# An LSTM step with a scanned cell, a split tanh and 48-column recurrent products, in a kernel of two recurrences

### What is the reference?

```python
def step(carry, xw_t):                     # LSTM, 128 steps, batch 8, width 128
    prev_h, prev_c = carry
    a = xw_t + prev_h @ Wh                 # xw_t = x_t @ Wx + b, Wh is 128 x 512
    i = jax.nn.sigmoid(a[:, :Hd])
    f = jax.nn.sigmoid(a[:, Hd:2 * Hd])
    o = jax.nn.sigmoid(a[:, 2 * Hd:3 * Hd])
    g = jnp.tanh(a[:, 3 * Hd:])
    next_c = f * prev_c + i * g
    next_h = o * jnp.tanh(next_c)
    return (next_h, next_c), next_h

h_next = jnp.tanh(h @ Wh + xw_t)           # RNN of layer 0, 128 steps, 16 steps ahead
y = rmsnorm(r * state, ln_w) @ Wo          # attention; state is a decayed running sum of k * v
out = routed + conv(x, 4 taps)             # output layer
```

### Which lines change?

The hidden parts are stored 48 columns wide, with 40 columns of zeros, and each recurrent product writes 48 columns, so that it adds zero to the columns of the five following places. The candidate gate gets a bank of its own; its products (but one) come after those of the other three gates, and ScalarE takes the tanh of the three gates and that of the candidate in two instructions. The cell is formed by one scan over triples (0, f, 1) and (g, g, (1 + f) c / 2). The cell's tanh now stands ahead of the RNN's, and the RNN product waits for the candidate's tanh. The output stage and the last normalisation lose their GpSimd work: VectorE does it, with a fused multiply-add for each tap, and the last normalisation's reciprocal root is formed from four columns with Newton steps in place of Ln and Exp over the whole tile. The input products stay in f32.

```diff
+WIDE = 6
...
-        hp = sb("hp", [128, 2, 2, B], F16)
-        gt = sb("gt", [128, 2, 5, B])
-        vv = sb("vv", [128, 2, B])
+        hp = sb("hp", [128, 2, 2, WIDE * B], F16)
+        ga = sb("gate_factors", [128, 2, 3, B, 3])
+        gb = sb("gate_terms", [128, 2, B, 3])
+        cells = sb("cells", [128, 3 * B])
+        half_c = sb("half_cell", [128, B])
...
-        def cell(c):
-
-            return PS[:, LB[c % 2], G4 * CHB:G4 * CHB + B]
+
+        def cell(t):
+
+            c, s = divmod(t, CH)
+            if c < 2 or s >= CH - 2:
+                return cells[:, :]
+            return PS[:, (c + 1) % 2, 4 * CHB:4 * CHB + 3 * B]
...
+        def candidate(c):
+
+            if c == 0:
+                return PS[:, LB[0], IFO:IFO + CHB]
+            return PS[:, 6 if c == 1 else c % 2, CHB:2 * CHB]
...
         def preload_bias(eng, c):
+
+            n = IFO if c else G4 * CHB
             eng.wait_ge(r_x2, c + 1)
             if c >= 2:
+                eng.wait_ge(l_ifo, (c - 1) * CH)
+            eng.matmul(PS[:, LB[c % 2], 0:n], bL3[0:BR, :], w("gate_rows")[0:BR, 0:n], start=True, stop=False,
+                       skip_group_check=True)
...
         def preload_gate(eng, c, g):
-            eng.matmul(gates(c).rearrange("p (s g b) -> p s g b", g=G4, b=B)[:, :, g, :],
-                       WxLs[:, g * 128:(g + 1) * 128],
+            if g == G4 - 1:
+                into = candidate(c).rearrange("p (s b) -> p s b", b=B)
+            else:
+                into = PS[:, LB[c % 2], 0:IFO].rearrange("p (s g b) -> p s g b", g=G4 - 1, b=B)[:, :, g, :]
+            eng.matmul(into, WxLs[:, g * 128:(g + 1) * 128],
...
         def lstm_step(eng, t):
             c, s = divmod(t, CH)
 
-            def into(g):
-                return gates(c)[:, (s * G4 + g) * B:(s * G4 + g + 1) * B]
+            def into(g, wide=1):
+                if g == G4 - 1:
+                    bank, at = (LB[0], IFO + s * B) if c == 0 else (6 if c == 1 else c % 2, CHB + s * B)
+                else:
+                    bank, at = LB[c % 2], (s * (G4 - 1) + g) * B
+                return PS[:, bank, at:at + wide * B]
+
+            def recur(g, i, part):
+                return eng.matmul(into(g, WIDE), Wh3[:, i, g * 128:(g + 1) * 128], hp[:, (t - 1) % 2, part, :],
+                                  start=False, stop=True, skip_group_check=True)
 
             if t == 0:
                 for g in range(G4):
                     mm = eng.matmul(into(g), WhLs[:, g * 128:(g + 1) * 128], H0[:, :], start=False,
                                     stop=True, skip_group_check=True)
-            else:
-
-                for part, ready, weights in ((0, l_hi, (0, 1, 2)), (1, l_lo, (0, 1))):
-                    eng.wait_ge(ready, t)
-                    for i in weights:
-                        for g in range(G4):
-                            mm = eng.matmul(into(g), Wh3[:, i, g * 128:(g + 1) * 128],
-                                            hp[:, (t - 1) % 2, part, :], start=False, stop=True,
-                                            skip_group_check=True)
+                    if g >= G4 - 2:
+                        mm.then_inc((l_mm, l_gmm)[g - (G4 - 2)], 1)
+                return
+            eng.wait_ge(l_hi, t)
+            for i in range(3):
+                for g in range(G4 - 1):
+                    recur(g, i, 0)
+            if c:
+                eng.wait_ge(r_h, min((c + LAG) * CH + s, T))
+            recur(G4 - 1, 0, 0)
+            eng.wait_ge(l_lo, t)
+            for i in range(2):
+                for g in range(G4 - 1):
+                    mm = recur(g, i, 1)
             mm.then_inc(l_mm, 1)
+            recur(G4 - 1, 1, 0)
+            recur(G4 - 1, 2, 0)
+            recur(G4 - 1, 0, 1)
+            recur(G4 - 1, 1, 1).then_inc(l_gmm, 1)
...
-            elif t == 17:
-                eng.wait_ge(k_var, cb + 1)
-                eng.preload_act_table_set("natural_log_exp_and_others")
-                eng.activation(sd[:, :], PS[:, 7, :], ACT.Ln, bias=eps[:, 0:1]).then_inc(k_rstd, 1)
-                eng.wait_ge(k_rstd, 2 * cb + 1)
-                eng.activation(sd[:, :], sd[:, :], ACT.Exp, scale=-0.5).then_inc(k_rstd, 1)
-                eng.preload_act_table_set("exp_and_others")
+            elif t == 16:
+                eng.wait_ge(k_newton, 2)
+                eng.activation(rs4[:, :], lf4[:, :], ACT.Exp, scale=-0.5 * LN2 / 2 ** 23, bias=eps[:, 1:2])\
+                   .then_inc(k_guess, 1)
...
+            elif k == 17:
+                if p == 0:
+                    eng.wait_ge(v_pad, 1)
+                eng.wait_ge(t_vv, p + 1)
+                src, by = tap(0)
+                conv(1, eng.tensor_scalar(cva[i][:, :], src, by, w("fcb"), ALU.mult, ALU.add))
+                src, by = tap(1)
+                conv(2, eng.scalar_tensor_tensor(cva[i][:, :], src, by, cva[i][:, :], ALU.mult, ALU.add))
+            elif k == 18:
+                src, by = tap(2)
+                conv(3, eng.scalar_tensor_tensor(cva[i][:, :], src, by, cva[i][:, :], ALU.mult, ALU.add))
+            elif k == 27:
+                src, by = tap(3)
+                conv(4, eng.scalar_tensor_tensor(cva[i][:, :], src, by, cva[i][:, :], ALU.mult, ALU.add))
+                conv(5, eng.tensor_tensor(cva[i][:, :], cva[i][:, :], x3[:, S], ALU.add))
...
                         if c < NCH:
+                            if c > LAG:
+                                eng.wait_ge(l_g, t + 1)
                             rnn_step(eng, c * CH + s)
+                        if s == CH - 2 and c + 1 < NCH:
+                            preload_rnn(eng, c + 1)
                         if c <= NCH:
                             if s == 0:
                                 ternary(eng, c - 1)
                             elif s == 1:
                                 preload_bias(eng, c - 1)
-                            elif s <= G4 + 1:
+                            elif s < G4 + 1:
                                 preload_gate(eng, c - 1, s - 2)
-                        if s == CH - 2 and c + 1 < NCH:
-                            preload_rnn(eng, c + 1)
+                            elif s == CH - 2:
+                                preload_candidate_bias(eng, c - 1, t)
+                            elif s == CH - 1:
+                                preload_gate(eng, c - 1, G4 - 1)
...
-                        eng.wait_ge(l_mm, t + 1)
+                        if c == LAG:
+                            eng.wait_ge(l_gmm, t + 1)
+                        else:
+                            eng.wait_ge(l_mm, t + 1)
                         if t >= 2:
                             eng.wait_ge(l_h, t - 1)
-                        eng.activation(gt[:, t % 2, 0:G4, :],
-                                       PS[:, LB[c % 2], s * G4 * B:(s + 1) * G4 * B]
+                        eng.activation(ga[:, t % 2, :, :, 1],
+                                       PS[:, LB[c % 2], s * 3 * B:(s + 1) * 3 * B]
                                        .rearrange("p (g b) -> p g b", b=B), ACT.Tanh, scale=1.0 / LIFT)\
-                           .then_inc(l_g, 1)
+                           .then_inc(l_ifo, 1)
+                        eng.wait_ge(l_gmm, t + 1)
+                        eng.activation(gb[:, t % 2, :, 0:2],
+                                       candidate(c - LAG)[:, s * B:(s + 1) * B].unsqueeze(2).to_broadcast([128, B, 2]),
+                                       ACT.Tanh, scale=1.0 / LIFT).then_inc(l_g, 1)
+                        eng.wait_ge(l_r, t + 1)
+                        eng.activation(tc[:, :], cell(t).rearrange("p (b k) -> p b k", k=3)[:, :, 2], ACT.Tanh,
+                                       scale=0.5).then_inc(l_t, 1)
                         if c < NCH:
                             rnn_tanh(eng, c * CH + s)
...
-                        eng.wait_ge(l_cp, t + 1)
-                        eng.activation(tc[:, :], cell(c), ACT.Tanh, scale=0.5).then_inc(l_t, 1)
                         last_act(eng, t)
...
-                eng.memset(gt[:, 0, 4, :], 0.0).then_inc(l_c, 1)
+                eng.memset(half_c[:, :], 0.0).then_inc(l_c, 1)
+                eng.wait_ge(pads, 11)
                 for c in range(LAG, NCH + LAG):
                     for s in range(CH):
                         t = (c - LAG) * CH + s
-                        cur, nxt = gt[:, t % 2, :, :], gt[:, (t + 1) % 2, :, :]
-
-                        eng.wait_ge(l_g, t + 1)
+                        factors, terms = ga[:, t % 2, :, :, :], gb[:, t % 2, :, :]
+
+                        eng.wait_ge(l_ifo, t + 1)
                         eng.wait_ge(l_c, t + 1)
-                        eng.scalar_tensor_tensor(vv[:, :, :], cur[:, 0:2, :], 1.0, cur[:, 3:5, :],
+                        eng.scalar_tensor_tensor(terms[:, :, 2], factors[:, 1, :, 1], 1.0, half_c[:, :],
                                                  ALU.add, ALU.mult).then_inc(l_v, 1)
                         eng.wait_ge(l_v, t + 1)
-
```

(130 more changed lines are left out.)

61 lines of the change are left out of this document (20 added, 41 removed).

### Where does the old version spend its time?

One profiled execution on the slowest core, in us unless ns is written; L12 is line 12 of the kernel. 1 busy time (PEld: TensorE's weight loads), 2 busy tenths in 40 slices (PEclk: granted clock), 3 DMA queues, 4 the chain that ended last, 5 costly groups with the idle time before them and its releaser, 6 DMA issues. The chain is left out here.

```text
span 752.7 us, 15323 instructions
## 1 busy us (share of the span) xinstructions
PE 622.2 (83%) x5434; PEld 495.1 (66%) x5434; DVE 588.0 (78%) x1544; ACT 453.5 (60%) x1124; POOL 426.8 (57%) x362
## 2 busy tenths in 40 slices
PE   6999688598886988769778879989999999898664
PEld 4333355386654866548658778878888888787553
DVE  4432989999999999999899995446666676767666
ACT  2525798988989899899788872343333333333221
POOL 0650699979999799999988990010220303030223
PEclk9999799979998999989889996555555555555555
DMA  9102134402344033330223310000000000000000
GB/s 368 57 0 77 42 112 147 113 15 98 112 120 112 17 98 119 113 111 25 90 83 100 112 57 1 3 2 2 1 7 2 6 3 4 2 6 2 5 6 7
DMA packets 21419, 44.34 MB, mean 59 GB/s; under 512 B 2400, under 2 KB 3552, under 8 KB 20960
## 3 DMA queue, kind: packets, MB, share of 16 engines
q1 hardware_dynamic: 21344, 43.37, 17.9%
HBM read 42.31 MB, written 1.05 MB: 58 GB/s over the span
## 5 line engine op out<-in xcount | busy, mean ns | idle before, releaser
L1208 PE MATMUL PS<-cf,hC 128*128 128x128 f32 x1024 | 144.8, 288 | 27.1 <-DVE hC L1392 14.8
L1208 PEld LDWEIGHTS PS<-cf,hC 128*128 128x128 f32 x1024 | 123.5, 149 | 50.0 <-POOL hC L1365 20.4
L1145 PE MATMUL PS<-hp,Wh 128*128 128x8 f16 x2540 | 92.8, 170 | 30.2 <-DVE hp L1864 28.5
L1145 PEld LDWEIGHTS PS<-hp,Wh 128*128 128x128 bf16 x2540 | 85.4, 106 | 47.7 <-DVE hp L1864 44.6
L1828 ACT ACTIVATE gt<-PS 128x32 f32<-128x32 f32 x128 | 25.2, 197 | 143.5 <-PE PS L1145 135.7
L1365 POOL TENSOR_TENSOR hC<-p,Crow 128x1024 f32<-128x1024 f32 x43 | 101.7, 2368 | 15.2 <-DVE p L1405 11.0
L1335 POOL TENSOR_TENSOR mid<-dtu,Brow 128x1024 f32<-128x1024 f32 x43 | 103.0, 2397 | 7.2 <-DVE dtu L600 5.6
L1405 DVE TENSOR_TENSOR_SCAN p<-PS,mid 128x1024 f32<-128x1024 f32 x44 | 99.9, 2278 | 3.2 <-POOL mid L1335 1.5
L1405 DVE TENSOR_TENSOR_SCAN p<-mid,PS 128x1024 f32<-128x1024 f32 x42 | 95.2, 2272 | 2.6 <-PE PS L1237 1.5
L1287 ACT ACTIVATE PS<-dt,Aneg 128x512 f32<-128x512 f32 x130 | 84.2, 681 | 9.0 <-DVE p L1405 4.2
L1302 ACT ACTIVATE p<-dtuT,p 128x256 f32<-128x256 f32 x190 | 82.2, 498 | 2.2 <-PE PS L1231 2.1
(11 more groups left out here) (332 smaller groups left out, 1318.3 us busy)
## 6 DMA issues: line engine op xcount, KB each, us to landing
Crow<-rows_bc SPq DMA_DIRECT2D x66, 256.0 KB, 3.2
Brow<-rows_bc SPq DMA_DIRECT2D x65, 256.0 KB, 3.4
p<-pack SPq DMA_DIRECT2D x1, 4133.0 KB, 16.4
cb<-conb SPq DMA_DIRECT2D x1, 1184.0 KB, 18.8
p<-pack SPq DMA_DIRECT2D x1, 1024.0 KB, 7.1
p<-pack SPq DMA_DIRECT2D x1, 528.5 KB, 3.6
rows_bc<-dtr SPq DMA_DIRECT2D x4, 128.0 KB, 3.2
y<-res SPq DMA_DIRECT2D x8, 64.0 KB, 1.6
```

The lines of the kernel that those rows point to most:

```text
L1145: mm = eng.matmul(into(g), Wh3[:, i, g * 128:(g + 1) * 128], hp[:, (t - 1) % 2, part, :], start=False, stop=True, skip_group_check=True)
L1208: mm = eng.matmul(PS[:, YB[q], at:at + 128], hC[g % RING][:, h, (2 * q + b) * 128:(2 * q + b + 1) * 128], ident, start=(n == 0 and at == 0 ...
```

### What were the times without the change?

| | |
|---|---|
| time, median of three runs | 754.99 us (753.68 to 755.53) |
| the profiled execution: its time, its span | 754.67 us, 752.7 us |
| busy in the span: TensorE, VectorE, ScalarE, GpSimd | 622.2, 588.0, 453.5, 426.8 us |
| granted TensorE clock, 452 to 456 us | 1.00 |
| granted TensorE clock, 459 us to the end | 0.50 |
| after the last LSTM product, 727 us to the end | 26 us |

### What did the forecast say?

The prediction took TensorE's loop at half clock to bound the LSTM step: 2.35 us over 112 steps, +27 us, less 8 us of savings, about 775 us. Likeliest was 772 us, range 730 to 800.

### Faster or slower?

The edit cost 6.3% of the run time.

The changed kernel takes 802.79 us (median of four runs, 801.54 to 803.17) where the kernel before takes 755.2: a ratio of 1.063 (95% interval 1.061 to 1.065), 47.6 us slower. The profiled execution took 803.17 us with a span of 801.4.

What follows compares the result with a forecast made beforehand.

Steps and rivals of the forecast that it cites:

- the slot work: In the LSTM step on TensorE: 0.3 to 0.95 us, ending with the RNN product at 2.0 to 2.6 us.
- The price of 48 columns: Recurrent products at 1.2 GHz: 40 ns each instead of about 29, so sixteen take 0.8 us instead of 0.73.
- The 1.9 us of an unobstructed step: LSTM chain from twenty products through tanh, cell update and second tanh to the new hidden part: stays near 1.9 us.
- The wait: TensorE holds the RNN product until the candidate tanh has ended, some 1.25 us after the hidden part.
- I estimate 2.35 us a step over the 112 steps with RNN: +27 us: LSTM steps with an RNN product, at half clock: 2.35 us each instead of 2.11, adding 27 us.
- "Perhaps 8 us" of savings: Four products before the first tanh, one VectorE link, two table loads and the output stage's GpSimd steps removed: perhaps 8 us.
- the four savings counted: Removed: four products before the first tanh, a VectorE link, two table loads, GpSimd output steps; perhaps 8 us together.
- The rival: In the LSTM, 48-column products bring TensorE's full clock throughout: slot work halves, 733 us; chance one in three.
- The estimate of 1.95: LSTM step at full clock: falls to the chain plus VectorE's added work, about 1.95 us.
- The sum: Whole kernel: +27 us for the LSTM steps, less 8 us of savings, about 775 us.

### Why was the prediction right or wrong?

The cause first. In the LSTM TensorE runs at half its clock (0.50) and sets the step: it does the twenty recurrent products, then the product of the RNN of layer 0, then what other products stand in the step (the slot work), and begins again. The change puts two things into this loop: 40 more columns in each of the twenty products, and a wait of the RNN product until ScalarE has taken the candidate gate's tanh. That is what makes the kernel 47.6 us slower (802.8 against 755.2 us). With products of 8 columns again the changed kernel took 775.0 us, with the wait taken out instead 779.2, and with both taken out 756.7. With both left in, but four unused products of 256 columns added to every step, the clock was 0.97 and the kernel took 748.6: there TensorE waits for the hidden state again. The same four products added to the kernel before left its clock at 0.50, and it took 819.0 us. What the kernel before would take at full clock is therefore open, and so is what moves the clock.

Point by point:

- *The direction and what bounds the step were right.* The prediction said slower, by a half clock that stays and by TensorE's loop. The chain that ended last in the changed kernel consists of recurrent products, two tanhs, the RNN product and slot work; of its 272 us from 472 to 744 us VectorE has 3.5.
- *The price of 48 columns was right, its share was not.* I had 40 ns from one product to the next in place of 29, and a traced step gives (0.98 - 0.215) / 19 = 0.040 us. The Trainium skill, "TensorE: Matmul & The Clock Gate", section "Back-to-back issue gap", gives for a product without its weight load the number of columns divided by 1.2 at the half clock, 40 ns for 48 columns; the trace agrees there, but for 8 columns the same formula gives an estimate of 7 ns, and 29 were measured. But I counted only the sixteen products ahead of the first tanh as a cost. All twenty count, because the RNN product comes after all of them: 0.22 us a step, and 27.8 us by the run with 8 columns.
- *The 1.9 us of an unobstructed step was a loose reading.* It runs from the start of the recurrent products (551.81) to the next hidden part (553.71). That leaves out the 0.22 us from a hidden part to the products that read it (551.59 to 551.81), and it has 0.14 us too much in it, as VectorE was busy with other work when the tanh ended: from the tanh to the cell update it took 0.43 us, and 0.29 in the step ahead.

```profile
550.60 0.20 ACT L1828 ACTIVATE gt<-PS 128x32 f32<-128x32 f32 x1 [1.05 <-PE PS L1145]
...
550.89 0.18 DVE L1851 SCALAR_TENSOR_TENSOR vv<-gt 128x16 f32<-128x16 f32 x1 [0.39 <-ACT gt L1828]
...
551.59 0.17 DVE L1864 TENSOR_TENSOR hp<-oo,tc 128x8 f16<-128x8 f32 x1 [0.16 <-ACT tc L1835]
...
553.01 0.17 DVE L1851 SCALAR_TENSOR_TENSOR vv<-gt 128x16 f32<-128x16 f32 x1
```

  The two nearly cancel, which was luck. In the changed kernel the same piece took 1.88 us (584.35 to 586.23), so a whole round of that chain is about 2.1 us at half clock, still less than TensorE's loop.
- *The wait was right.* Predicted was an RNN product some 1.25 us behind the hidden part; in a traced step (near 583 us) it started 1.28 us after the recurrent products.
- *The step that failed is "I estimate 2.35 us a step over the 112 steps with RNN: +27 us".* Measured were 2.58: the RNN products of 106 such steps start from 471.6 to 742.1 us, 270.5 / 105 (before: 470.0 to 693.8, 2.13). The term in it that was too small is the slot work. The sum was 1.25 us to the RNN product, 0.43 for it, and slot work of 0.3 to 0.95 us; 2.35 leaves 0.67 for it. The measured step leaves 2.58 - 1.28 - 0.43 = 0.87, of which 0.06 us are waiting (6.3 us in all ahead of the recurrent products' weight loads from 472 to 744 us). In the traced step it was 0.72 us and in the one ahead of it 1.0. So the LSTM's stretch grew by 47.2 us and not by 27. It would have been better to start from the measured mean of 2.13, which has the true slot work in it, and to add.
- *The same 47.2 us told as an addition.* The width is in TensorE's loop as long as the wait is, and arrives in full: 28 us. The wait opens pauses of 42.7 us in the weight loads ahead of the RNN product, but those ahead of the recurrent products shrink from 47.7 to 22.0 us, by 25.7, so it adds 17 us net (18.3 by the runs with 8 columns, with and without it). The two make 45 us.
- *"Perhaps 8 us" of savings didn't come.* With width and wait taken out the rest of the change took 756.7 against 754.3 us: 2 us more, not 8 less. (Taking out the wait also puts all twenty products ahead of the first tanh again, one of the four savings counted; what that one is worth by itself no run shows.) Behind the last LSTM product the kernel before needed 25.7 us and the changed one 25.5. GpSimd's convolution there ran beside VectorE, which had its own list of small steps to do, and has no piece of the chain that ended last behind 727 us. The taps now stand in VectorE's list, at 0.36 us each, and its busy time there went from 15.9 us (728.0 to 752.7) to 20.0 (776.0 to 801.4). The taps of the changed kernel in the chain that ended last:

```profile
778.62 0.36 DVE tail_conv L1774
779.00 0.36 DVE tail_conv L1776
779.39 0.36 DVE tail_conv L1779
```

  and a tap of the kernel before on GpSimd in its timeline, beside a step of VectorE's router:

```profile
743.32 0.60 POOL L1781 TENSOR_SCALAR tail_tap<-vp,p 128x128 f32<-128x128 f32 x1
...
743.50 0.21 DVE L1682 TENSOR_SCALAR tail_s<-tail_tl 128x8 f32<-128x8 f32 x1 [0.90 <-ACT tail_tl L1619]
```

- *The rival was real but not taken.* A full clock was given one chance in three, with 733 us. It was there for the first 10.6 us of the LSTM (460.2 to 470.8), in the end at 2.03 us a step (the first eight steps don't have the wait yet), and then went. With 0.97 of the clock and the four added products the kernel took 749 us, not 733: a step of 2.06 us where I had put 1.95. The estimate of 1.95 rests on the 1.9 us above.
- *The sum.* Forecast were 775 us, and 772 as likeliest in a range of 730 to 800; measured 803. Of the 28 us between the sum and the measured time 20 are the step (47 us in place of 27) and 8 the savings that didn't come.

### What carries over to other kernels?

Before you price an addition to a loop, ask which engine's loop is full and at what clock: if it is the engine that gets the addition, it arrives at the end at the prices of the clock that is granted there, less the idle time that this engine had elsewhere in the same loop (here 42.7 us of new pauses took the place of 25.7 us of old ones). Start from the measured mean of the step, not from one traced step. A second use of a PSUM bank is such an addition too, if the engine must then wait for another's read; look for the hole in the weight loads, which is wider than the idle time of the products. A device meant to hold the clock, as wider products can be, has to be judged by the granted clock of the whole stretch: where it doesn't hold it, its cost is paid at half speed.

### What did the runs show of the hardware that was not expected?

Being busy didn't bring TensorE's clock back here. The kernel before with four unused products of 256 columns added to each step had TensorE busy for 274.3 of the 276 us from 464 to 740 us, and the granted clock was 0.50; it took 819.0 us. The Trainium skill, "TensorE: Matmul & The Clock Gate", section "What's actually happening", says that activity releases the throttle; with busy time as the measure of activity this trace doesn't agree (busy us of TensorE first, the clock third from the end of the line):

```profile
464.00:740.00 276.00, 274.28 (x3015) 239.28 (x3015) 136.68 (x925) 74.69 (x354) 35.62 (x71) 0.50 0.01 3
```

The same four products went with a clock of 0.97 in the changed kernel, where the recurrent products have 48 columns (TensorE busy for 235.1 of 261.5 us), and with 0.50 in the kernel before, where they have 8. The products stood elsewhere in the step in the two kernels, so the width isn't isolated as the reason. With 48 columns and nothing added the clock fell to 0.50 in both kernels, at 470.8 us in the changed one and near 473 us in the kernel before, where it was 0.53 in the mean from 560 to 760 us.

In the changed kernel the clock fell in the middle of a regular stretch: four steps of 2.02 to 2.03 us, TensorE busy 3.17 of 4 us, ran at 1.00 up to 470.8 us, and the next step at 0.50. The wait for the candidate's tanh begins only with the ninth step, so it isn't what brought the clock down; what did is open. Two steps of it in the timeline, at the full clock and as it falls:

```profile
468.77 0.77 PE L1167 MATMUL PS<-hp,Wh 128*128 128x48 f16 x20 [0.50 <-DVE hp L1923]
...
469.38 0.37 PE L1099 MATMUL PS<-hr,p 128*128 128x8 f32 x2
...
470.80 0.98 PE L1167 MATMUL PS<-hp,Wh 128*128 128x48 f16 x20 [0.72 <-DVE hp L1923]
...
471.60 0.57 PE L1099 MATMUL PS<-hr,p 128*128 128x8 f32 x2
```

The brackets show 0.50 and 0.72 us of waiting for the hidden state: at full clock TensorE is not the engine that sets the step.
